# Routed expert layer: the first two expert tiles built from SBUF by 0/1 products, expert table ahead of token table

## The chip, the cores and the metric

One NeuronCore of a Trainium2 chip runs the whole program. The metric is the device time of one execution in microseconds (us), as the median of several runs. Beside it stands one profiled execution, from whose trace all rows below come.

## The reference, cut to what matters

The program is one decoder layer on x of shape 2 x 512 x 128, in float32: causal self-attention with 16 heads, cross-attention over 32 context rows, and a mixture of 8 experts, each of the three on a layer norm of x and added to x. Only the last part is touched:

```
logits = LN(x) @ router_w.T ; e = argmax(logits)          # one of 8 experts for each of 1024 tokens
out    = x + down_w[e] @ (silu(gate_w[e] @ LN(x)) * (up_w[e] @ LN(x)))   # inner width 352
```

## The kernel before

**Stages.** Attention and cross-attention fill the span up to about 128 us. The eight tiles of 128 tokens then leave cross-attention in steps of a software pipeline (steps 2 to 11 of the loops on each engine). Each finished tile t is normalised into `xn3[:, t]` on ScalarE (ACT) and written with its residual `x2` to `rows_dram` by SyncE.

**Routing.** VectorE (DVE) chooses the expert of each token (`choose`), TensorE (PE) counts tokens per expert (`counts`), and DVE gives every token a slot (`slots_first` for the tiles 0 to 4, `slots_second` for the tiles 5 to 7). Slots are grouped in units of 32 that share one expert; four units make an expert tile of 128 slots, and there are NS = 10 expert tiles. Two tables follow. The token table `token_at` says which token stands in each slot (`tokens` on DVE builds 0/1 and index factors, `tokens` on PE multiplies them, and L999 copies the result out). The expert table `unit_expert` says which expert each unit has (L995 to L1003). After that PE issues 11 products on a tile `warm`, whose result nobody reads.

**The expert loop.** For expert tile n the steps are called here as follows, with their functions:

- gather: POOL's indirect DMA of 128 rows of `rows_dram` into `routed[:, n]` (L653), after all of `rows_out` and `token_at`; the scatters of results (L659) stand behind all ten gathers on POOL's queue
- A(n): PE transposes `routed` (`mx_a`, L1423), ACT copies it to `routed_t` (L516)
- B(n): gate and up products (`mx_b`, L1425); each of the four 32-row strips has its own expert. Strip 0 reads the weights in place, strips 1 to 3 read copies in `gate_up_unit`, made by DVE (`copy_gate_up`)
- S(n): ACT's silu (L522); H(n): DVE's product with the up half (L1011)
- C(n): PE's three transposes of `hidden` (L1445 to L1447), and ACT's two copies into `hidden_t` (`mx_c`)
- D(n): the down products (`mx_d`, L1450), then DVE's Y(n), which adds the residual (L1019), and POOL's scatter
- K(n): ACT copies the down weights of strips 1 and 2 to `down_unit[:, n % 2]` (`copy_down`, L532); DVE copies those of strip 3 (`copy_last_down`). The buffers are double, so K(n) first waits for D(n-2): `act.wait_ge(s["y_mm"], n - 1)`. After this wait it loads four offsets from `unit_expert` into registers.

Every engine executes its list in program order. Before, step s of PE is A(s), B(s-1), C(s-2), D(s-3), and step s of ACT is A(s), S(s-1), C(s-2), K(s-2). K(0) and K(1) precede the loop.

Of the kernel before, what the change touches and what calls it, by code (L numbers as in the profile page):

```python
# [30 lines left out]
ALU = mybir.AluOpType  # L31
# [3 lines left out]
P = 128  # L35
# [25 lines left out]
WARM_LATER = 11  # L61
# [22 lines left out]
def decoder_layer(nc, x, ctx_t, w_attn, b_attn_qk, b_attn_v, w_proj, b_proj, wq_t, wk, wv, wo, bo,  # L84
# [4 lines left out]
    with ExitStack() as ctx:  # L89
# [3 lines left out]
        def sem(name):  # L93
# [73 lines left out]
        hidden_t = room[:, o0:o0 + 2 * IC * P].rearrange("p (n c q) -> p n c q", n=2, c=IC)  # L167
        o_sb = sb("o_sb", [P, T])
# [81 lines left out]
            out_done1 out_done2 out_done3 units_counted beyond_found old_slots beyond_chosen  # L250
            shift_known units_placed bm_ready rstd2 rstd3 vg_ready xb_ready
# [26 lines left out]
        STACK_ON_ACT = (0, 2, 4, 5, 6, 7)  # L278

# [73 lines left out]
        def _(act):  # L353
# [158 lines left out]
            def mx_a(n):  # L512
                act.wait_ge(s["routed_tr"], n + 1)
                if n >= 2:
                    act.wait_ge(s["up_mm"], n - 1)
                copy(routed_t[:, n % 2, :], bank(0)[:, 0:P]).then_inc(s["routed_t_ready"], 1)  # L516
# [151 lines left out]
        def _(dve):  # L668
# [108 lines left out]
            def routing_consts():  # L777

                for j in range(0, P, NS * STRIPS):
                    n = min(NS * STRIPS, P - j)  # L780
                    v.tensor_scalar(minus_places[:, j:j + n], unit_index[:, 0:n], -1.0, -float(j), ALU.mult, ALU.add)\
                        .then_inc(s["consts_made"], 1)
                v.tensor_scalar(tiles_at[:], unit_index[:, 0:NS], float(P), BIG, ALU.mult, ALU.add)\
                    .then_inc(s["consts_made"], 1)
                v.tensor_scalar(token_base[:], token_number, token_number[:, 0:1], float(-NT * P), ALU.subtract,
                                ALU.add).then_inc(s["consts_made"], 1)
# [146 lines left out]
            def tokens(lo, hi):  # L933
# [14 lines left out]
                dve.wait_ge(s["place_known"], 1 + (lo > 0))  # L948
# [4 lines left out]
            def slots_second():  # L953
# [7 lines left out]
                    .then_inc(s["units_counted"], 1)  # L961

                v.scalar_tensor_tensor(out=beyond[:], in0=over_t(units_new[:, 0], n), scalar=float(RR), in1=rank,
                                       op0=ALU.mult, op1=ALU.is_le).then_inc(s["beyond_found"], 1)
                dve.wait_ge(s["units_counted"], 1)
                link(v.tensor_tensor(units_new[:, 1], units_so_far[:, 1], units_so_far[:, 0], ALU.subtract))
                v.tensor_tensor_scan(units_end[:, 1 + E:1 + 2 * E], units_new[:, 1], zeros_e[:], units_end[:, E:E + 1],
                                     ALU.add, ALU.add).then_inc(s["units_placed"], 1)
                v.scalar_tensor_tensor(out=slot_e[:, tiles], in0=over_t(old_start, n), scalar=float(RR), in1=rank,
                                       op0=ALU.mult, op1=ALU.add).then_inc(s["old_slots"], 1)  # L970
                dve.wait_ge(s["beyond_found"], 1)
                v.tensor_tensor(beyond[:], beyond[:], chosen_bf[:, tiles], ALU.mult).then_inc(s["beyond_chosen"], 1)
                dve.wait_ge(s["units_placed"], 1)

                v.tensor_tensor(shift[:], start, old_end[:], ALU.subtract).then_inc(s["shift_known"], 1)
                dve.wait_ge(s["old_slots"], 1)
                link(v.tensor_tensor(slot_e[:, tiles], slot_e[:, tiles], chosen_bf[:, tiles], ALU.mult))
                dve.wait_ge(s["beyond_chosen"], 1)
                dve.wait_ge(s["shift_known"], 1)
                link(v.scalar_tensor_tensor(out=beyond[:], in0=beyond[:], scalar=float(RR), in1=over_t(shift[:], n),  # L980
                                            op0=ALU.mult, op1=ALU.mult))
                link(v.tensor_tensor(slot_e[:, tiles], slot_e[:, tiles], beyond[:], ALU.add))
                link(v.tensor_reduce(slot_f[:, tiles], slot_e[:, tiles], AX.X, ALU.add))
                tokens(TA, NT)

            for step in range(2, NT + LN3_LAG):
# [8 lines left out]
            link(v.scalar_tensor_tensor(out=past[:], in0=units_end[:, 1:1 + 2 * E], scalar=token_number[:, 0:1],  # L995
                                        in1=end_weight[:], op0=ALU.is_le, op1=ALU.mult))
            v.tensor_reduce(ends_past[:], past[:], AX.X, ALU.add).then_inc(s["ends_counted"], 1)
            dve.wait_ge(s["tokens_mm"], 1)
            v.tensor_copy(token_at[:], bank(0)[:, 0:NS]).then_inc(s["token_at_ready"], 1)  # L999
            dve.wait_ge(s["units_mm"], 1)  # L1000
            for which, step in ((0, 2 * I), (1, IC * D)):
                v.tensor_scalar(unit_expert[0:1, which, :], bank(4)[0:1, 0:NS * STRIPS], float(E - 1), float(step),  # L1002
                                ALU.min, ALU.mult).then_inc(s["experts_known"], 1)  # L1003
# [28 lines left out]
            def copy_gate_up(n):  # L1032
# [4 lines left out]
                for j, off in list(enumerate(offs))[1:]:  # L1037
# [5 lines left out]
            for n in range(2):  # L1043
                copy_gate_up(n)
                copy_last_down(n)
# [11 lines left out]
        def _(pe):  # L1057
# [250 lines left out]

            def st_e(t):
# [7 lines left out]
            def st_e2(t):  # L1317
# [10 lines left out]
                last.then_inc(s["x2_mm"], 1)  # L1328

            def st_f(t):  # L1330
# [5 lines left out]
                nc.tensor.transpose(bank(2)[:, 0:P], x2[:, t, :], ident).then_inc(s["x2_tr"], 1)  # L1336

# [8 lines left out]
            def counts(batch, lo, hi):  # L1346
# [11 lines left out]
                for t in range(lo):  # L1358
                    add(0, unit_share[:], t)
                    for k in range(hi - lo):  # L1360
                        add(1 + k, ones_bf[:], t)
                pe.wait_ge(s["chosen_ready"], batch + 1)
# [20 lines left out]
            def tokens(lo, hi):  # L1383
# [4 lines left out]
                pe.wait_ge(s["token_parts_ready"], 2 if lo == 0 else 4)  # L1388
# [8 lines left out]
            tokens(0, TA)  # L1397
            counts(1, TA, NT)
            tokens(TA, NT)
# [7 lines left out]
            pe.wait_ge(s["experts_known"], 2)  # L1407
            first_gate_up = {}

            def find_gate_up(n):  # L1410

                first_gate_up[n] = pe.value_load(unit_expert[0:1, 0, STRIPS * n:STRIPS * n + 1],
                                                 min_val=0, max_val=(E - 1) * 2 * I)

            find_gate_up(0)

            def mx_a(n):
                pe.wait_ge(s[f"routed_in{n}"], 16)
                if n == 0:
                    pe.wait_ge(s["token_at_ready"], 1)  # L1420
                if n >= 1:
# [3 lines left out]
            def mx_b(n):  # L1425
# [4 lines left out]
                pe.wait_ge(s["gate_up_copied"], (STRIPS - 1) * (n + 1))  # L1430
# [19 lines left out]
            def mx_d(n):  # L1450
# [3 lines left out]
                pe.wait_ge(s["down_copied"], (STRIPS - 2) * (n + 1))  # L1454
# [74 lines left out]
```

## Time and profile before

| | us |
|---|---|
| median of 3 runs | 187.54 (187.5 to 189.17) |
| the profiled execution | 187.83 |
| its span, first to last instruction | 186.1 |
| mean granted TensorE clock | 0.968 of full speed |

The 1.7 us between the execution's time and its span lie outside the instructions. Busy shares in the profile are shares of the span. "PE" is the matmul part of TensorE, "PEld" its weight loads. A time in a row is a start, counted from the first instruction of the span.

### The profile page before, as it was taken

The numbers are of one execution on the slowest core, as the hardware profiler recorded it, in microseconds if no ns is written. First come the engines' busy times: TensorE is split into PE (matmuls) and PEld (weight loads), VectorE is DVE, ScalarE is ACT, GpSimd is POOL, SyncE is SP. The second block draws the span as 40 slices with busy tenths as digits, with TensorE's granted clock in tenths as the row PEclk, the third lists the DMA queues.
The fourth block names the chain that finished last, engine by engine and source line by source line (L and its number), as shares of the span: only waits on it lengthen the run. The fifth ranks groups of instructions, "written<-read, shape, count | busy, mean of one in ns | idle before, by whom it ended". The sixth has DMA issues, their size and how long they took to land. (4 is left out here: it accounts for less than half of the span.)

```text
span 186.1 us, 4484 instructions
## 1 busy us (share of the span) xinstructions
PE 161.4 (87%) x1430; PEld 87.3 (47%) x1431; DVE 134.1 (72%) x524; ACT 105.6 (57%) x212; POOL 91.0 (49%) x186
## 2 busy tenths in 40 slices
PE   7899798989999999999998969699873999999960
PEld 2375386433444444443443336578662324545540
DVE  1775599888797979797754259887887749797620
ACT  3155657384848484857576634557754334666650
POOL 6275045544444444435348414567772578624342
PEclk9999999999999999999999999999995589999998
DMA  4997583603050405000000089500111033210000
GB/s 123 254 264 249 138 201 121 163 2 114 22 129 5 127 2 131 2 0 7 0 2 0 5 310 434 214 32 28 58 58 60 28 112 84 76 35 18 28 21 12
DMA packets 10835, 17.06 MB, mean 92 GB/s; under 512 B 1858, under 2 KB 8900, under 8 KB 10556
## 3 DMA queue, kind: packets, MB, share of 16 engines
q1 hardware_dynamic: 9596, 14.81, 26.1%
q0 software_dynamic: 800, 1.84, 3.4%
q8 instruction: 12, 0.20, 0.5%
q10 hardware_dynamic: 416, 0.13, 0.3%
q14 instruction: 11, 0.09, 0.2%
HBM read 12.97 MB, written 3.80 MB: 90 GB/s over the span
## 5 line engine op out<-in xcount | busy, mean ns | idle before, releaser
L743 DVE CUSTOM_DVE_ANT_0 scored<-ps,late_keys 128x512 bf16<-128x512 f32 (+3 forms) x128 | 56.5, 487 | 11.0 <-PE ps L1059 10.0
L443 ACT ACTIVATE probs<-ps 128x1024 f32<-128x1024 f32 (+3 forms) x64 | 41.9, 697 | 22.8 <-PE ps L1059 22.5
L618 POOL TENSOR_SCALAR_AFFINE_SELECT probs<-probs 128x256 f32<-128x256 f32 x64 | 26.0, 410 | 38.1 <-ACT probs L443 37.5
L1059 PE MATMUL ps<-ks,qs 72*128 72x512 bf16 (+3 forms) x128 | 33.5, 304 | 3.8 <-DVE mx L743 2.8
L1059 PE MATMUL ps<-qs,ks 74*128 74x512 bf16 (+3 forms) x128 | 26.9, 299 | 0.1
L1059 PE MATMUL ps<-probs,vg 128*32 128x512 f32 (+3 forms) x256 | 23.9, 444 | 0.3 <-POOL probs L618 0.2
L1059 PEld LDWEIGHTS ps<-ks,qs 72*128 72x128 bf16 x128 | 10.1, 97 | 22.0 <-DVE mx L743 17.2
L659 POOL DMA_INDIRECT out<-probs,token_at x10 | 10.1, 1014 | 13.0 <-DVE probs L1019 12.4
L1038 DVE COPY ks<-qs 128x704 f32 x30 | 14.7, 545 | 1.2 <-DVE unit_expert L1002 0.8
L1059 PEld LDWEIGHTS ps<-qs,ks 74*128 74x128 bf16 x128 | 11.8, 98 | 7.0 <-ACT probs L443 1.1
L653 POOL DMA_INDIRECT probs<-rows_dram,token_at x10 | 11.2, 1125 | 7.7 <-DVE token_at L999 5.0
L1059 PE MATMUL ps<-qs,routed_t 128*32 x40 | 13.7, 464 | 0.2 <-issue 0.2
L1059 PE MATMUL ps<-ks,routed_t 128*32 128x352 f32 x120 | 13.8, 464 | 0.0
L637 POOL TENSOR_TENSOR xp<-xe,xs_sum 128x512 f32<-128x512 f32 x8 | 8.4, 1049 | 9.1 <-DVE xs_sum L860 9.1
L1059 PE MATMUL ps<-warm 128*128 128x512 bf16 x24 | 10.4, 612 | 1.7 <-POOL warm L556 1.4
L355 ACT ACTIVATE qs<-ks 128x384 f32 x20 | 9.2, 513 | 3.3 <-DVE unit_expert L1002 3.3
L743 DVE DVE_READ_ACCUMULATOR2_ANT mx<- 128x1 f32 x128 | 10.6, 83 | 0.0
L1059 PE MATMUL ps<-bm_sb,xp_t 128*128 128x128 f32 x64 | 8.8, 280 | 0.7 <-ACT xp_t L355 0.7
L1059 PE MATMUL ps<-ks,probs 128*32 (+1 forms) x60 | 8.4, 276 | 0.9 <-ACT probs L355 0.6
L1011 DVE TENSOR_TENSOR hidden<-ps,act_gate 128x352 f32<-128x352 f32 x10 | 5.2, 523 | 5.5 <-ACT act_gate L522 2.7
L1059 PEld LDWEIGHTS ps<-probs,vg 128*32 128x32 f32 x256 | 5.1, 107 | 8.1 <-issue 5.6
L1059 PE MATMUL ps<-qs,probs 128*32 128x128 f32 (+1 forms) x180 | 8.6, 277 | 0.0
(190 smaller groups left out, 316.1 us busy)
## 6 DMA issues: line engine op xcount, KB each, us to landing
qs<-in_gate_up SPq DMA_DIRECT2D x1, 2816.0 KB, 9.6
qs<-q_parts_dram SPq DMA_DIRECT2D x21, 96.0 KB
ks<-k_parts_dram SPq DMA_DIRECT2D x21, 96.0 KB
ks<-in_down SPq DMA_DIRECT2D x1, 1536.0 KB, 12.8
k_parts_dram<-part SPq DMA_DIRECT2D x4, 256.0 KB, 2.6
rows_dram<-row SPq DMA_DIRECT2D x8, 128.0 KB
q_parts_dram<-part SPq DMA_DIRECT2D x6, 128.0 KB, 2.5
x_sb<-in_x SPq DMA_DIRECT2D x2, 256.0 KB, 4.8
```

The lines of the kernel that those rows point to most:

```text
L355: return nc.scalar.activation(dst, src, ACT.Copy)
L443: nc.scalar.activation(probs[:, kt, 2 * pair:2 * pair + 2, kt * P:T], ps[:, bk:bk + 2, kt * P:T], ACT.Exp, scale=float(DH) ** -0.5).then_i ...
L618: nc.gpsimd.affine_select(out=blk, in_=blk, compare_op=ALU.is_ge, fill=0.0, base=0, pattern=[[0, 2], [1, P]], channel_multiplier=-1)\
L637: nc.gpsimd.tensor_tensor(xp[:, t % 2, :].rearrange("p (h j) -> p h j", h=XH), xe[:, t % 2, :].rearrange("p (h j) -> p h j", h=XH), xs_sum ...
L653: nc.gpsimd.indirect_dma_start(routed[:, n, :], None, rows_dram, bass.IndirectOffsetOnAxis(ap=token_at[:, n:n + 1], axis=0))\
L659: nc.gpsimd.indirect_dma_start(out.rearrange("b t d -> (b t) d"), bass.IndirectOffsetOnAxis(ap=token_at[:, n:n + 1], axis=0), y_sb[:, n % ...
L743: read = v.tensor_tensor_reduce(out=scored[:, u % 2, keys], in0=bank(S_BANK[u % 2])[:, keys], in1=late_keys[:, T - w:T], scale=1.0, scalar ...
L1011: v.tensor_tensor(hidden[:, n % 2, :], bank(3 + n % 2)[:, 0:I], act_gate[:, n % 2, :], ALU.mult)\
L1038: v.tensor_copy(gate_up_unit[:, n % 2, j - 1, :], gate_up_sb[:, bass.ds(off, 2 * I)])\
L1059: return nc.tensor.matmul(o, lhs, rhs, start=start, stop=stop)
```

## The change

Three things are done.

1. **Expert tiles 0 and 1 are built.** DVE compares the 256 slot numbers of these tiles (`slot_places`) with each token's slot `slot_f`, eight times, once per token tile (`one_hots`, 128 x 256 float32 each). PE multiplies `xn3[:, t]` with them and sums over t in bank 6 (`build`). The result is already transposed, so A(0) and A(1) on PE are gone, and ACT copies `routed_t` from bank 6. The gathers of tiles 0 and 1 remain, for the residual in Y(n), but as third and fifth.
2. **The expert table comes first.** `past` and `ends_past` move into `slots_second`; `experts_of_units` runs ahead of the second half of the token table. `at_place` is split into three parts (0 to 1, 2 to 3, 4 to 7). `token_at` is copied out after DVE's first `copy_gate_up`. Of the 11 filler products 5 remain, in two places. ACT takes two of three gate/up copies of tile 0 and one of tile 1, and POOL takes K(0).
3. **New orders in the expert loop.** They are written out by hand on PE and ACT; on DVE the loop stays.

```diff
 ACT:
-            copy_down(0)
+            copy_gate_up(0, 1)
+            mx_a(0)
+            copy_gate_up(0, 2)
+            mx_a(1)
+            copy_gate_up(1, 1)
+            mx_b(0)
             copy_down(1)
-            for step in range(NS + 4):
-                for fn, lag in ((mx_a, 0), (mx_b, 1), (mx_c, 2)):
-                    if 0 <= step - lag < NS:
-                        fn(step - lag)
-                if 2 <= step - 2 < NS:
-                    copy_down(step - 2)
+            mx_b(1)
+            for n in range(NS):
+                mx_c(n)
+                if n + 2 < NS:
+                    mx_a(n + 2)
+                    mx_b(n + 2)
+                    copy_down(n + 2)
 POOL:
+            pool.wait_ge(s["experts_in"], 32)
+            pool.wait_ge(s["experts_known"], 2)
+            offs = tile_offsets(pool, 1, 0, (E - 1) * IC * D)
+            for j in range(1, STRIPS - 1):
+                nc.gpsimd.tensor_copy(down_unit[:, 0, j - 1, :], down_sb[:, bass.ds(offs[j], IC * D)])\
+                    .then_inc(s["down_pool"], 1)
-            for n in range(NS):
+            for n in (2, 3, 0, 4, 1, *range(5, NS)):
                 nc.gpsimd.indirect_dma_start(routed[:, n, :], None, rows_dram,
 DVE:
+            def one_hots(lo, hi):
+                if lo == 0:
+                    dve.wait_ge(s["places_made"], 1)
+                for t in range(lo, hi):
+                    v.tensor_scalar(one_hot[:, t, :], slot_places[:], slot_f[:, t:t + 1], None, ALU.is_equal)\
+                        .then_inc(s["one_hot_ready"], 1)
                 if step == TA + 5:
                     tokens(0, TA)
+                    one_hots(0, TA)
+            at_places(0, 2)
             choose(1, TA, NT)
+            at_places(2, 4)
             slots_second()
+            experts_of_units()
+            dve.wait_ge(s["slot_step"], 9)
+            one_hots(TA, NT)
+            tokens(TA, NT)
+            at_places(4, NT)
...
+            copy_gate_up(0)
+            dve.wait_ge(s["tokens_mm"], 1)
+            v.tensor_copy(token_at[:], bank(0)[:, 0:NS]).then_inc(s["token_at_ready"], 1)
+            copy_gate_up(1)
+            copy_last_down(0)
+            copy_last_down(1)
 PE:
+            def build(lo, hi):
+                if lo == 0:
+                    pe.wait_ge(s["place_known"], 1)
+                for t in range(lo, hi):
+                    pe.wait_ge(s["one_hot_ready"], t + 1)
+                    pe.wait_ge(s["xn3_ready"], t + 1)
+                    last = mm(bank(6)[:, 0:BW], xn3[:, t, :], one_hot[:, t, :], start=(t == 0), stop=(t == NT - 1))
+                if hi == NT:
+                    last.then_inc(s["built_mm"], 1)
 # build(0, 1) at the end of the last st_e2, build(1, 2) at that of the last st_f,
 # build(2, 3) in counts(1) ahead of its wait for the choice
-            tokens(0, TA)
             counts(1, TA, NT)
-            tokens(TA, NT)
+            build(3, TA)
+            tokens(0, 4)
             pe.wait_ge(s["ends_counted"], 1)
             mm(bank(4)[0:1, 0:NS * STRIPS], ends_past[:], ident[:, 0:NS * STRIPS]).then_inc(s["units_mm"], 1)
-            for _ in range(WARM_LATER):
-                mm(bank(2), warm[:, 0:P], warm[:])
+            filler(WARM_UNITS)
+            find_gate_up(0)
+            find_gate_up(1)
+            build(TA, NT)
+            tokens(4, NT)
+            filler(WARM_LAST)
...
-            for step in range(NS + 3):
-                if 1 <= step < NS:
-                    find_gate_up(step)
-                for fn, lag in ((mx_a, 0), (mx_b, 1), (mx_c, 2), (mx_d, 3)):
-                    if 0 <= step - lag < NS:
-                        fn(step - lag)
+            mx_b(0)
+            mx_b(1)
+            mx_c(0)
+            mx_d(0)
+            mx_a(2)
+            mx_c(1)
+            for n in range(2, NS):
+                find_gate_up(n)
+                mx_b(n)
+                if n + 1 < NS:
+                    mx_a(n + 1)
+                if n >= 3:
+                    mx_c(n - 1)
+                if n == 2:
+                    mx_d(1)
+                elif n >= 4:
+                    mx_d(n - 2)
+            mx_d(NS - 2)
+            mx_c(NS - 1)
+            mx_d(NS - 1)
```

## Rows read from the trace of the kernel before

**Rows 1.** The page: busy shares, and the granted clock in 40 slices

```profile
PE 161.4 (87%) x1430; PEld 87.3 (47%) x1431; DVE 134.1 (72%) x524; ACT 105.6 (57%) x212; POOL 91.0 (49%) x186
PEclk9999999999999999999999999999995589999998
```

**Rows 2.** DVE in order of time, routing to the first weight copies

```profile
137.92 0.91 DVE L950 TENSOR_SCALAR at_place<-minus_places,minus_place 128x128 bf16<-128x128 bf16 x5
139.73 0.18 DVE L894 TENSOR_REDUCE logit_max<-ps 128x3 f32<-128x24 f32 x1 [0.49 <-PE ps L1059]
141.27 0.17 DVE L960 TENSOR_SCALAR units_so_far<-ps 128x8 f32<-128x8 f32 x1 [0.50 <-PE ps L1059]
142.95 0.17 DVE L938 TENSOR_SCALAR tile_of<-slot_f 128x3 f32<-128x3 f32 x1
144.57 0.17 DVE L999 CAST token_at<-ps 128x10 int32<-128x10 f32 x1
144.99 0.29 DVE L1002 TENSOR_SCALAR unit_expert<-ps 1x40 int32<-1x40 f32 x2 [0.25 <-PE ps L1059]
146.12 1.50 DVE L1038 COPY ks<-qs 128x704 f32 x3 [0.84 <-DVE unit_expert L1002]
```

**Rows 3.** The ten gathers: duration ns min/median/max, first and last start; their landing

```profile
L653 POOL DMA_INDIRECT probs<-rows_dram,token_at x10: 945/1093/1459, 145.6 to 158.7; - x10
DMA to landing us min/median/max: 2.7/3.0/3.9
```

**Rows 4.** PE and ACT in order of time, into the loop

```profile
127.40 1.02 PE L1059 MATMUL ps<-a_sb,xn_t 128*128 128x512 f32 x2
145.99 1.76 ACT L355 ACTIVATE qs<-ks 128x384 f32 x4 [3.30 <-DVE unit_expert L1002]
150.01 0.28 ACT L355 ACTIVATE routed_t<-ps 128x128 f32<-128x128 f32 x1 [2.26 <-PE ps L1423]
150.43 0.31 PE L1423 MATMUL ps<-cst,probs 128*128 128x128 f32 x1 [0.46 <-ACT routed_t L355]
150.67 0.48 PE L1059 MATMUL ps<-qs,routed_t 128*32 x1
152.25 0.48 PE L1059 MATMUL ps<-qs,routed_t 128*32 x1
```

**Rows 5.** PE in order of time: B(4); B(8), D(6) first and last, B(9)

```profile
160.42 0.48 PE L1059 MATMUL ps<-qs,routed_t 128*32 x1
172.32 0.48 PE L1059 MATMUL ps<-qs,routed_t 128*32 x1
174.12 0.30 PE L1059 MATMUL ps<-ks,probs 128*32 x1
174.70 0.28 PE L1059 MATMUL ps<-qs,probs 96*32 96x128 f32 x3
174.80 0.46 PE L1059 MATMUL ps<-qs,routed_t 128*32 x1
```

**Rows 6.** ACT and DVE in order of time, the last rounds

```profile
176.68 0.55 ACT L355 ACTIVATE probs<-ps 128x256 f32<-128x256 f32 x2 [0.58 <-PE ps L1447]
177.12 0.93 ACT L355 ACTIVATE qs<-ks 128x384 f32 x2
177.96 0.55 ACT L355 ACTIVATE probs<-ps 128x256 f32<-128x256 f32 x2
175.78 0.36 DVE L1029 COPY qs<-ks 128x384 f32 x1 [0.44 <-issue]
180.65 0.29 DVE L1019 TENSOR_TENSOR probs<-ps,probs 128x128 f32<-128x128 f32 x1 [0.94 <-PE ps L1059]
```

**Rows 7.** Stretches: us, busy of PE, PEld, DVE, ACT, POOL, granted clock, DMA share, GB/s

```profile
115.00:118.00 3.00, 1.15 (x11) 0.96 (x10) 2.96 (x11) 0.91 (x2) 2.31 (x3) 1.00 1.01 429
144.00:150.00 6.00, 5.43 (x19) 2.17 (x20) 4.46 (x15) 1.76 (x4) 3.45 (x3) 0.50 0.15 44
152.00:176.00 24.00, 23.31 (x348) 11.49 (x344) 19.59 (x47) 14.95 (x46) 12.32 (x12) 1.00 0.19 54
```

More of the change, by code:

```diff
@@ L60 @@
 WARM_AGAIN = 2
-WARM_LATER = 11
+WARM_UNITS = 3
+WARM_LAST = 2
+BUILT = 2
+BW = BUILT * P
 WARM = 12
@@ L971, in slots_second @@
[L971 to L978, printed above, removed]
@@ L979, in slots_second @@
-                dve.wait_ge(s["shift_known"], 1)
+                                       op0=ALU.mult, op1=ALU.add).then_inc(s["slot_step"], 1)
+                dve.wait_ge(s["slot_step"], 2)
+                v.tensor_tensor(beyond[:], beyond[:], chosen_bf[:, tiles], ALU.mult).then_inc(s["slot_step"], 1)
+                dve.wait_ge(s["slot_step"], 3)
+                v.tensor_tensor(shift[:], start, old_end[:], ALU.subtract).then_inc(s["slot_step"], 1)
+                v.scalar_tensor_tensor(out=past[:], in0=units_end[:, 1:1 + 2 * E], scalar=token_number[:, 0:1],
+                                       in1=end_weight[:], op0=ALU.is_le, op1=ALU.mult).then_inc(s["slot_step"], 1)
@@ L980, in slots_second @@
+                dve.wait_ge(s["slot_step"], 4)
+                v.tensor_tensor(slot_e[:, tiles], slot_e[:, tiles], chosen_bf[:, tiles], ALU.mult)\
+                    .then_inc(s["slot_step"], 1)
+                dve.wait_ge(s["slot_step"], 7)
+                v.tensor_reduce(ends_past[:], past[:], AX.X, ALU.add).then_inc(s["ends_counted"], 1)
+                dve.wait_ge(s["slot_step"], 5)
+                dve.wait_ge(s["slot_step"], 6)
                 link(v.scalar_tensor_tensor(out=beyond[:], in0=beyond[:], scalar=float(RR), in1=over_t(shift[:], n),
@@ L981, in slots_second, with experts_of_units @@
                                             op0=ALU.mult, op1=ALU.mult))
+                dve.wait_ge(s["slot_step"], 8)
                 link(v.tensor_tensor(slot_e[:, tiles], slot_e[:, tiles], beyond[:], ALU.add))
-                link(v.tensor_reduce(slot_f[:, tiles], slot_e[:, tiles], AX.X, ALU.add))
-                tokens(TA, NT)
+                v.tensor_reduce(slot_f[:, tiles], slot_e[:, tiles], AX.X, ALU.add).then_inc(s["slot_step"], 1)
+            def experts_of_units():
+                dve.wait_ge(s["units_mm"], 1)
+                for which, step in ((0, 2 * I), (1, IC * D)):
+                    v.tensor_scalar(unit_expert[0:1, which, :], bank(4)[0:1, 0:NS * STRIPS], float(E - 1), float(step),
+                                    ALU.min, ALU.mult).then_inc(s["experts_known"], 1)
@@ L991, in _ @@
                     tokens(0, TA)
+                    one_hots(0, TA)
+            at_places(0, 2)
             choose(1, TA, NT)
+            at_places(2, 4)
             slots_second()
[L995 to L1003, printed above, removed]
+            experts_of_units()
[3 more added lines that the diff above has]
+            at_places(4, NT)
             def mx_b(n):
@@ L1036, in copy_gate_up @@
                 offs = tile_offsets(dve, 0, n, (E - 1) * 2 * I)
-                for j, off in list(enumerate(offs))[1:]:
+                for j, off in list(enumerate(offs))[1 + gate_up_on_act(n):]:
                     v.tensor_copy(gate_up_unit[:, n % 2, j - 1, :], gate_up_sb[:, bass.ds(off, 2 * I)])\
@@ L1306, in _, with find_gate_up, filler @@
             mm(bank(2)[:, 0:E], centre[:], router_sb[:]).then_inc(s["centred_mm"], 1)
+            first_gate_up = {}
+            def find_gate_up(n):
+                if n == 0:
+                    pe.wait_ge(s["experts_known"], 2)
+                first_gate_up[n] = pe.value_load(unit_expert[0:1, 0, STRIPS * n:STRIPS * n + 1],
+                                                 min_val=0, max_val=(E - 1) * 2 * I)
+            def build(lo, hi):
[7 more added lines that the diff above has]
+                    last.then_inc(s["built_mm"], 1)
+            def filler(n):
+                for _ in range(n):
+                    mm(bank(3), warm[:, 0:P], warm[:])
             def st_e(t):
@@ L1328, in st_e2 @@
                 last.then_inc(s["x2_mm"], 1)
+                if t == NT - 1:
+                    build(0, 1)
             def st_f(t):
@@ L1361, in counts @@
                         add(1 + k, ones_bf[:], t)
+                if batch == 1:
+                    build(2, 3)
                 pe.wait_ge(s["chosen_ready"], batch + 1)
@@ L1429, in mx_b @@
                 pe.wait_ge(s["routed_t_ready"], n + 1)
-                pe.wait_ge(s["gate_up_copied"], (STRIPS - 1) * (n + 1))
+                pe.wait_ge(s["gate_up_act"], sum(gate_up_on_act(k) for k in range(n + 1)))
+                pe.wait_ge(s["gate_up_copied"], sum(STRIPS - 1 - gate_up_on_act(k) for k in range(n + 1)))
                 for start, base, name, free in ((0, 1, "gate_mm", "silu_done"), (I, 3, "up_mm", "hidden_ready")):
```

63 lines of the change are left out of this document (38 added, 25 removed).

## The prediction, made before the kernel was run

> **What bounds the kernel now.** I read the page first, then the trace by stages, then PE, DVE, ACT and POOL in order of time. On the page the reader is to see PE busiest, at 87% of the span, and a hole in its clock late in the span [rows 1]. The hole belongs to routing. DVE works down one chain: choice at 139.73, slots at 141.27, token factors from 142.95, `token_at` at 144.57, `unit_expert` at 144.99 [rows 2]. Behind it stand the gathers: the first is issued at 145.6 and such a DMA lands after 2.7 to 3.9 us [rows 3]. B(0) starts at 150.67 and B(1) at 152.25 [rows 4]; PE has run at half clock (0.50) from 144 to 150 [rows 7].
>
> From tile 3 on PE itself is the bound, with 23.31 of 24 us busy [rows 7]. B(4) starts at 160.42 and B(8) at 172.32, so a tile costs 11.90/4 = 2.98 us [rows 5]. Here ACT is busy 14.95 of 24 us, so it has room, but only as long as nothing blocks its list. From B(9) at 174.80 to the last Y at 180.65 there are 5.85 us [rows 5, 6].
>
> **The start.** (a) Five one-hot compares take the place of five `at_place` instructions, which took 0.91 us together. Compares of 256 floats are not in the trace. The nearest rows are the 128-wide ones, 0.91/5 = 0.18 each, and the 704-wide float copies, 1.50/3 = 0.50 each [rows 2]; I take 0.27, bounds 0.18 and 0.50. That adds 0.4 us, which partly fills DVE's idle 0.49 ahead of the second choice. build(0) now stands on PE ahead of the logits of tile 6, and all products of the last steps queue behind it. A float product of 512 columns took 1.02 us from the start of its first to the end of its second half [rows 4], so one of 256 costs up to 0.51 and somewhat less in a row of such; I take 0.43. I put the second choice at 140.1, 0.4 us late. The two and two `at_place` instructions lie in DVE's idle 0.49 and 0.50 [rows 2] and cost nothing; without that cover they would cost 0.7 us.
>
> (b) `slots_second` takes as long as before (142.95 - 141.27 = 1.7). Its new `past` and `ends_past` feed PE's units product, which stands behind build(3,5), 0.9 us, about as long as DVE needs. So `unit_expert` is ready at 143.7, not 145.3: 1.6 us gained. ACT, which started its first copy 145.99 - 145.28 = 0.7 us after the table, starts at 144.6. The three one-hots end at 144.4, the last build at 145.0.
>
> (c) DVE still has the token factors (0.75 us), four `at_place` (0.7), a register load (0.84 exposed [rows 2], partly hidden here) and one 0.50 copy: B(0) can start at about 147.1, 3.6 us early, and B(1), after the two other DVE copies, at 148.7, 3.5 early. The price is `token_at`, which waits behind DVE's copy: about 147.0 instead of 144.6. Tile 2's rows then land at 147.1 + 0.9 + 3.2 = 151.2. POOL's two copies lie ahead of that, beside nothing that waits.
>
> (d) Then the lead is used up. DVE has two single-strip copies with exposed loads (0.36 + 0.44 each [rows 6]) ahead of H(0): H(0) at 150.1, C(0) 150.7, D(0) 152.0, A(2) 152.7, B(2) 153.4. ACT's order puts K(2) between S(2) and C(1), so D(1) comes at 156.3 and B(3) at 157.2. The same once more gives B(4) at 160.3. Before, B(4) was at 160.42 [rows 5]. The start is worth 0.1 us at B(4), bounds -1.5 and +2.
>
> **The loop: where a new wait stands.** ACT's new order is C(n-2), A(n), S(n), K(n), C(n-1), A(n+1). K(n) waits for D(n-2), since the down buffer is double. PE's round from n = 4 on is B(n), A(n+1), C(n-1), D(n-2). So ACT stands at K(n) until the last product of the round, and C(n-1) and A(n+1) are queued behind it. PE's next instruction is B(n+1), which needs ACT's A(n+1). PE idles meanwhile. Before, K(n) waited for a product one round old and never stood still. K(2) and K(3) are spared, as D(0) and D(1) come ahead of B(2) and B(3); K(4) to K(8) delay B(5) to B(9), five times.
>
> The round then is a closed chain. On PE, B's first product to the end of D: 174.70 + 0.28 - 172.32 = 2.66, and A between B and C 0.15 [rows 5]: 2.81. Then a register load on ACT after the wait: a four-register load fits into 0.44 behind other work (176.68 to 177.12), a load on DVE is exposed by 0.44 with another 0.29 under an add, and 0.7 passed after the table; I take 0.55, bounds 0.40 and 0.75. Then the two copies, 177.96 - 177.12 = 0.84, C's two copies 0.44 [rows 6], A's copy to PE's next product 150.43 - 150.01 = 0.42 [rows 4], and 0.05 for the hop from PE. Sum 2.81 + 2.30 = 5.11, against 2.98: +2.13 per round, five rounds, **+10.7 us**. ACT's own work is not longer; only its place is.
>
> **The tail.** After B(9): C(8), D(7) 2.66, then K(9) 0.60 + 0.84, C(8)'s copies 0.64, D(8) 0.69, C(9) to its end 0.55, its copies 0.59 and 0.14 to PE, D(9) 0.86, Y 0.07: 7.64, against 5.85: **+1.8 us**. POOL's scatters start only behind ten later gathers, but the rounds are long enough to take them.
>
> **The clock.** PE would now idle 2.3 us in every round of 5.1. The trace shows both answers: with PE busy 1.15 of 3 us the clock stayed at 1.00, and it fell in the slice from 139.6 on, in which PE had only tiny products and waits, and stayed at 0.50 through the routing [rows 1, 7]. In the routing, the builds should rather hold it. In the loop a fall at worst doubles PE's 2.8 us for a round. I take half a round for one fall, 1.4, and one such fall; bounds 0 and five falls, 7.
>
> Sum: -0.1 + 10.7 + 1.8 + 1.4 = +13.8. The profiled execution would go from 187.83 to 201.6 (its span from 186.1 to 199.9). That execution stands 0.3 above the median of 187.54, so the forecast is **201.3 us**.
>
> **One rule from the notes.** POOL's issue of a gather took 0.95 to 1.46 us [rows 3], the short ones mostly where DVE had no float copies, and all early gathers now stand beside such copies; up to 0.5 us of that is in the landing above. The Trainium skill (SBUF — State Buffer, in the section on two separate sides) says that a DVE float copy locks GpSimd out of a shared port, so that it cannot write its descriptors; its next section has such a DMA at some 3100 ns instead of 620. The trace agrees in direction but with a ratio of 1.5, not 5. By the page's ratio tile 2's rows would be some 2.5 us late, which is the third rival.
>
> **Rivals.** (1) *The clock falls in most rounds.* For it: an idle 2.3 us in each. Against: the stretch with 38% busy at full clock. Time: 201.3 + four more falls of 1.4 = 207, up to 210. (2) *Faster: the lead of the start survives.* Its place is the wait at K(n): if D(n-2) were done when ACT gets there, the round would stay at PE's 2.8 to 3.0 us, the 3.5 us lead of B(1) would shrink only by the late gathers, and the time would be 184 to 187. It decides where D(n-2) ends before S(n), which the written order of PE excludes from n = 4 on; it speaks against it that nothing in the rows reorders an engine's work. (3) *Gathers starved.* Tile 2's rows land 2.5 us late, B(2) to B(4) move by 2, and the time is 203.5. Against: at most 3.9 us were seen. (4) *The build does not free B(0)*, since DVE's chain or a half clock holds it: three builds and two B at half speed cost up to 3 us more, of which 1 to 2 reach B(4); with the stall of the loop 203.
>
> **How the numbers follow.** The forecast with its sizes has 0.70, the clock 0.17, starved gathers 0.04, a late B(0) 0.04, the lead kept 0.05. The range reaches down by the shortest load (six times 0.15 = 0.9), the better start (1.5), no fall of the clock (1.4) and somewhat shorter hops: 201.3 - 3.8 = 197.5, and, as one round fewer may stall, to 196. Up it takes the clock's rival: 209. Faster by over 1% has 0.05, within 1% 0.03, slower by over 1% 0.92; 1% is about what a measurement of this kernel tells from no change.
>
> **What would show it.** Right: B(0) near 147; B(4) near 160; from B(5) on rounds of about 5 us, in which ACT's K(n) starts 0.5 us after the last product of D(n-2) and PE waits 2.3 us for the copy into `routed_t`; gathers from 148 on; ten Y at intervals of 5. Wrong: rounds of 3 us, K(n) starting right behind S(n), B(4) away from 160 by over 2 us, or a granted clock of 0.5 over much of the loop. The sum is most open in the load after the wait, counted six times, and in the clock.

## The result and the profile after

The changed kernel takes **208.91 us** (median of 4 runs, 206.9 to 209.93), beside 188.25 (187.5 to 189.17, 4 runs) for the kernel before: ratio 1.1091, 95% interval [1.1037, 1.1146]. Forecast were 201.3, range 196 to 209, with 0.92 on slower. The sign and the mechanism held; the likeliest value was 7.6 us too low, and the result lies where the rival of the falling clock stood. It is inside the range by 0.1 us, and that is luck: the range reached so far only because it took in that rival. The profiled execution took 209.93, its span is 208.1, its mean granted clock 0.924.

The page of the changed kernel, against [rows 1]: the busy times of DVE, ACT and POOL have grown by 1.1 us at most, PE's by 9.1, and the granted clock is low over the last fifth of the span.

```profile
PE 170.5 (82%) x1439; PEld 92.5 (44%) x1439; DVE 134.9 (65%) x530; ACT 106.5 (51%) x213; POOL 92.1 (44%) x188
PEclk9999999999999999999999999999699976787555
```

**The wait.** The waits of the changed kernel from 140 to 208 us (engine, line, waited for: us in total, times, longest). The first row is K(4) to K(9) on ACT. The second is PE: 0.97 at B(4), and 2.15 or 2.16 at each of B(5) to B(9), whose copy into `routed_t` is queued behind K.

```profile
ACT qs L366 <- PE ps L1121: 17.5, 6, 3.5
...
PE ps L1121 <- ACT routed_t L366: 11.8, 6, 2.2
```

One such round on ACT and PE, in order of time. D(2)'s last group starts at 163.96 and is over at 164.24; K(4) starts at 164.73; C(3)'s and A(5)'s copies follow it, and B(5) starts at 166.39. Before, K(8) started at 177.12 right behind C(8)'s copies, with no wait [rows 6].

```profile
163.96 0.28 PE L1121 MATMUL ps<-qs,probs 96*32 96x128 f32 x3
164.73 0.94 ACT L366 ACTIVATE qs<-ks 128x384 f32 x2 [1.93 <-PE ps L1121]
165.57 0.53 ACT L366 ACTIVATE probs<-ps 128x256 f32<-128x256 f32 x2
165.99 0.27 ACT L366 ACTIVATE routed_t<-ps 128x128 f32<-128x128 f32 x1
166.39 0.79 PE L1121 MATMUL ps<-qs,routed_t 128*32 x1 [2.15 <-ACT routed_t L366]
```

**The rounds.** PE, the first product of B(0), B(4) and B(9), and the last Y on DVE. B(5) to B(9) follow at intervals of 4.92, 6.38, 6.51, 6.51 and 6.50 us, where [rows 5] have 2.98; the 0.79 of the row above, against 0.48 in [rows 5], shows a slower clock.

```profile
149.07 0.48 PE L1121 MATMUL ps<-qs,routed_t 128*32 x1 [0.33 <-DVE ks L1097]
161.47 0.48 PE L1121 MATMUL ps<-qs,routed_t 128*32 x1 [0.97 <-ACT routed_t L366]
192.29 0.48 PE L1121 MATMUL ps<-qs,routed_t 128*32 x1 [2.16 <-ACT routed_t L366]
202.72 0.29 DVE L1078 TENSOR_TENSOR probs<-ps,probs 128x128 f32<-128x128 f32 x1 [2.77 <-PE ps L1121]
```

Stretches of the changed kernel (us, busy of PE, PEld, DVE, ACT, POOL, granted clock, DMA share, GB/s): the pause ahead of the last builds, the builds, the first long round, the stalled loop, the tail. The first long round is still nearly at full clock; from 164 to 198 the mean was 0.73. Between its two levels, 1.00 and 0.50, that is about half of the time at 0.50 (an estimate from the mean).

```profile
144.00:145.00 1.00, 0.00 (x0) 0.00 (x0) 0.93 (x5) 0.53 (x1) 0.77 (x2) 1.00 0.00 0
146.00:149.00 3.00, 2.75 (x14) 1.29 (x13) 1.10 (x4) 1.28 (x4) 0.01 (x1) 0.50 0.00 0
161.50:166.40 4.90, 2.75 (x45) 1.41 (x46) 3.33 (x10) 2.00 (x6) 3.89 (x4) 0.97 0.31 83
164.00:198.00 34.00, 21.32 (x231) 9.87 (x219) 11.27 (x29) 11.34 (x34) 7.66 (x8) 0.73 0.06 18
192.30:203.00 10.70, 7.65 (x94) 4.38 (x94) 1.75 (x5) 2.38 (x7) 1.96 (x2) 0.55 0.04 14
```

**The start.** DVE and PE of the changed kernel, routing to the first weight copies, against [rows 2]. The second choice is at 139.94, `unit_expert` at 143.15. Then PE stands still for 1.44 us ahead of its last builds. The row names DVE's one-hots, but the last of them is over at 144.21, and the builds start at 145.19, behind two register loads. The builds take 2.49 us, and `token_at` waits for the products queued behind them.

```profile
139.94 0.18 DVE L933 TENSOR_REDUCE logit_max<-ps 128x3 f32<-128x24 f32 x1
143.15 0.28 DVE L1036 TENSOR_SCALAR unit_expert<-ps 1x40 int32<-1x40 f32 x2
143.36 0.85 DVE L1044 TENSOR_SCALAR probs<-slot_places,slot_f 128x256 f32<-128x256 f32 x3
145.19 2.49 PE L1121 MATMUL ps<-probs,row 128*128 128x256 f32 x6 [1.44 <-DVE probs L1044]
147.91 0.17 DVE L1104 CAST token_at<-ps 128x10 int32<-128x10 f32 x1 [1.57 <-PE ps L1121]
```

**Where the 22 us went.** From its B(4) on, each step of the profiled execution can be set against the forecast. The full-clock values in the third column come from the third experiment below, which keeps the wait and holds the clock.

| | forecast | measured | how |
|---|---|---|---|
| start, to B(4) | -0.1 | +1.05 | 161.47 - 160.42 |
| wait, B(4) to B(9) | +10.7 | +10.2 | 5 x 4.92 = 24.6, less 174.80 - 160.42 = 14.38 |
| wait, tail | +1.8 | +1.8 | 7.63 less 5.85 |
| clock | +1.4 | +9.0 | loop 30.82 - 24.6 = 6.2; tail 10.43 - 7.63 = 2.8 |
| sum, to the last Y | +13.8 | +22.07 | 202.72 - 180.65 |

This execution was the longest of the four, so it shows the clock's part at its largest.

### The profile page after: what moved, and what is told of

The parts are those of the page before. It is cut to its first block and busy times, and to the rows that moved or that the text cites. A ratio compares the mean times of both kernels' runs of the same rounds, so it can differ in the third digit from the quotient of the medians.

```text
span 208.1 us, 4528 instructions
## 1 busy us (share of the span) xinstructions
PE 170.5 (82%) x1439; PEld 92.5 (44%) x1439; DVE 134.9 (65%) x530; ACT 106.5 (51%) x213; POOL 92.1 (44%) x188
## 5 line engine op out<-in xcount | busy, mean ns | idle before, releaser
L1121 PE MATMUL ps<-qs,routed_t 128*32 x40 | 17.1, 563 | 12.7 <-ACT routed_t L366 11.8
L693 POOL DMA_INDIRECT out<-probs,token_at x10 | 10.2, 1024 | 31.2 <-DVE probs L1078 30.6
L366 ACT ACTIVATE qs<-ks 128x384 f32 x18 | 8.4, 515 | 17.5 <-PE ps L1121 17.5
L1121 PE MATMUL ps<-ks,routed_t 128*32 128x352 f32 x120 | 17.3, 566 | 0.0
L1121 PE MATMUL ps<-ks,probs 128*32 (+1 forms) x60 | 11.4, 342 | 4.6 <-ACT probs L366 4.6
L1121 PEld LDWEIGHTS ps<-qs,routed_t 128*32 128x32 f32 x40 | 4.0, 119 | 20.3 <-issue 20.3
L1097 DVE COPY ks<-qs 128x704 f32 x27 | 12.7, 521 | 0.3 <-issue 0.3
L1121 PE MATMUL ps<-qs,probs 128*32 128x128 f32 (+1 forms) x180 | 11.5, 342 | 0.0
L1121 PEld LDWEIGHTS ps<-ks,probs 128*32 128x32 f32 (+1 forms) x60 | 7.2, 136 | 7.9 <-issue 7.7
L536 ACT ACTIVATE act_gate<-ps 128x352 f32<-128x352 f32 x10 | 4.6, 462 | 10.8 <-PE ps L1121 10.8
## 6 DMA issues: line engine op xcount, KB each, us to landing
ks<-in_down SPq DMA_DIRECT2D x1, 1536.0 KB, 12.5
```

The costliest lines, as they stand in the source:

```text
L366: return nc.scalar.activation(dst, src, ACT.Copy)
L536: nc.scalar.activation(act_gate[:, n % 2, :], bank(1 + n % 2)[:, 0:I], ACT.Silu)\
L693: nc.gpsimd.indirect_dma_start(out.rearrange("b t d -> (b t) d"), bass.IndirectOffsetOnAxis(ap=token_at[:, n:n + 1], axis=0), y_sb[:, n % ...
L1097: v.tensor_copy(gate_up_unit[:, n % 2, j - 1, :], gate_up_sb[:, bass.ds(off, 2 * I)])\
L1121: return nc.tensor.matmul(o, lhs, rhs, start=start, stop=stop)
```

## The experiments

Times after these edits are medians, ratios stand against runs of the kernel before on the same chip. Where two traces are compared by position, the second choice on DVE is the zero, as the stages ahead of it end up to 1.7 us later in some executions.

### 1. K(n) one place later in ScalarE's list

```diff
                 if n + 2 < NS:
                     mx_a(n + 2)
                     mx_b(n + 2)
-                    copy_down(n + 2)
+                if 2 <= n + 1 < NS:
+                    copy_down(n + 1)
```

> The changed kernel with ScalarE's down copies K one place later in its list, K(n+1) behind S(n+2), so that each waits for a product one round old. Theory of the wait (K(n) waits for the round's last product, and C and A are queued behind it): rounds of 2.9 to 3.1 us from B(4) on, clock at full speed in the loop, tail 5.9 to 6.5 us, 187 to 190 us in all. Rival, the late gathers and the new order on TensorE are the cause: rounds stay above 4 us, over 198 us. Rival, the clock falls for another reason: rounds of 3 us only in part, clock under 0.9 in the loop, 193 to 200 us.

Measured: 188.54 us (187.68 to 192.02, 10 runs); ratio 1.0029 [0.9987, 1.0071]. The whole loss of the changed kernel is gone with one line, and so is the low clock: 1.00 from 152 to 176. ACT and PE of this kernel in one round: K(n) follows S(n+1) with no wait, and B to B is 3.0 to 3.1 us. What PE still waits for is a DVE copy, for 0.24 us.

```profile
165.97 0.46 ACT L536 ACTIVATE act_gate<-ps 128x352 f32<-128x352 f32 x1 [1.19 <-PE ps L1122]
166.40 0.94 ACT L366 ACTIVATE qs<-ks 128x384 f32 x2
167.25 0.53 ACT L366 ACTIVATE probs<-ps 128x256 f32<-128x256 f32 x2
167.66 0.27 ACT L366 ACTIVATE routed_t<-ps 128x128 f32<-128x128 f32 x1
168.13 0.48 PE L1122 MATMUL ps<-qs,routed_t 128*32 x1 [0.24 <-DVE ks L1098]
```

### 2. The kernel before, with only K(n) one place earlier

```diff
             for step in range(NS + 4):
                 for fn, lag in ((mx_a, 0), (mx_b, 1), (mx_c, 2)):
+                    if fn == mx_c and 2 <= step - 1 < NS:
+                        copy_down(step - 1)
                     if 0 <= step - lag < NS:
                         fn(step - lag)
-                if 2 <= step - 2 < NS:
-                    copy_down(step - 2)
```

> The kernel before with nothing changed but K(n) one place earlier on ScalarE, between S(n) and C(n-1). Theory of the wait: K(n) again stands at the last product of the round, but only C(n-1) is queued behind it, the copy of A for the next B is already done; C's copies then come 1.9 us after D, PE has B to do meanwhile (1.6 us to its next C), so each round loses 0.3 to 0.5 us: 190 to 192 us. Rival (the place of K on ScalarE does not matter by itself, the new TensorE order does): 188 us, no change.

Measured: 197.17 us (196.96 to 198.72, 4 runs); ratio 1.0521 [1.0458, 1.0584]. So the wait costs in the old kernel too, with nothing built. The size was missed by 5 to 7 us. I had counted on B to cover the wait, as A(n+1) is no longer queued behind it. But another chain closes. C has a single PSUM bank, so the transposes of the next C wait for the copies of this one, and those now stand behind K. ACT and PE of this kernel in order of time:

```profile
157.68 0.94 ACT L355 ACTIVATE qs<-ks 128x384 f32 x2 [1.82 <-PE ps L1059]
158.52 0.52 ACT L355 ACTIVATE probs<-ps 128x256 f32<-128x256 f32 x2
159.19 0.30 PE L1445 MATMUL ps<-cst,hidden 128*128 128x128 f32 x1 [0.20 <-ACT probs L355]
160.16 0.29 PE L1059 MATMUL ps<-ks,probs 128*32 x1 [0.45 <-issue]
160.74 0.28 PE L1059 MATMUL ps<-qs,probs 96*32 96x128 f32 x3
161.50 0.94 ACT L355 ACTIVATE qs<-ks 128x384 f32 x2 [1.95 <-PE ps L1059]
```

The period is read from it, with 161.02 as the end of D: K 0.84, C's copies to the next transpose 159.19 - 158.52 = 0.67, transposes and PE's register load 0.97, D 161.02 - 160.16 = 0.86, load and hop to the next K 0.48: 3.82. The rounds from B(3) to B(8) in the trace are 3.76 to 3.97.

### 3. The wait kept, the clock held

Seven products on the tile `warm`, which nobody reads, stand where PE would idle.

```diff
                 elif n >= 4:
                     mx_d(n - 2)
+                    for _ in range(7):
+                        mm(bank(3 + (n + 1) % 2), warm[:, 0:P], warm[:])
```

> The changed kernel with seven filler products behind each D(n-2) of the loop from tile 4 on, in TensorE's idle 2.15 us. Separates the wait from the clock. If the clock's part is as read from the trace (rounds 6.5 against 4.9 us, tail 10.4 against 7.6): clock at full speed in the loop, rounds 4.9 to 5.1 us, 200 to 202 us. If the longer rounds come from something else than the clock: no change from 209 us, or slower by the fillers.

Measured: 201.0 us (199.72 to 201.86, 4 runs); ratio 1.0681 [1.0626, 1.0736]. The rounds are 4.92 throughout. One of them on ACT, with the B on PE in it: K(n) still waits 1.93 us, PE's gap is filled but for 0.53, and the granted clock is 1.00 where it was 0.73.

```profile
165.71 0.94 ACT L366 ACTIVATE qs<-ks 128x384 f32 x2 [1.93 <-PE ps L1121]
167.37 0.48 PE L1121 MATMUL ps<-qs,routed_t 128*32 x1 [0.53 <-ACT routed_t L366]
```

The stretch of the stalled loop (columns as above):

```profile
164.00:198.00 34.00, 26.90 (x340) 12.95 (x338) 12.58 (x32) 11.87 (x36) 10.53 (x11) 1.00 0.07 23
```

By the medians the loss splits into 208.91 - 201.0 = 7.9 us of clock and some 13 us that are there at full clock, of which 12 are the wait by the table above.

### 4. The register load ahead of the wait

```diff
+                offs = tile_offsets(act, 1, n, (E - 1) * IC * D)
                 if n >= 2:
                     act.wait_ge(s["y_mm"], n - 1)
-                offs = tile_offsets(act, 1, n, (E - 1) * IC * D)
```

> The changed kernel with K's register load ahead of its wait for D(n-2), not behind it. Theory: 0.49 us pass from the end of D to K's first copy, of which about 0.4 are the load, six times: 2 to 3 us less, 206 to 207 us, and K starts 0.1 us after D. Rival, the 0.49 us are the way of the signal from TensorE: no change, 209 us.

Measured: 203.68 us (198.4 to 207.79, 5 runs); ratio 1.087 [1.0808, 1.0931]. In the profiled execution the round is 4.59 us, so the load behind the wait costs 4.92 - 4.59 = 0.33 per round, not the 0.55 that I had put into the sum; K(n)'s wait shrank from 1.93 to 1.60.

```profile
165.53 0.48 PE L1121 MATMUL ps<-qs,routed_t 128*32 x1 [1.81 <-ACT routed_t L366]
168.45 0.94 ACT L366 ACTIVATE qs<-ks 128x384 f32 x2 [1.60 <-PE ps L1121]
```

In that round D ends at 168.30, and K starts 0.15 us later, not 0.49.

The median was missed by 2 to 3 us. The times of the five runs were 198.4, 200.59, 203.68, 204.54 and 207.79 at mean granted clocks of 0.996, 0.988, 0.957, 0.948 and 0.917: the lower the clock, the longer the run, over 9 us for one and the same program. Even the shortest is slower than the kernel before. Only the 198.4 was profiled, so that the others differ in nothing but the clock is not shown. A load that is 0.33 shorter six times is worth 2.0 us at full clock; the rest of the gain over 208.91 goes with the clock.

### 5. Register loads of B(0) and B(1) behind the last builds

On top of the first experiment:

```diff
             filler(WARM_UNITS)
+            build(TA, NT)
             find_gate_up(0)
             find_gate_up(1)
-            build(TA, NT)
             tokens(4, NT)
```

> The kernel of e1 (K one place later) with TensorE's two register loads (find_gate_up 0 and 1) behind the three last builds, not ahead of them. Theory: the loads hold TensorE for 1.3 to 1.4 us while the one-hots are ready, and in that pause the clock falls. So the builds start 1.2 us after the expert table, not 1.9; B(0) comes 1 to 2 us earlier against the second choice of experts (9.1 us before), and the clock stays up. What of it reaches the end depends on B(2), which waits for the gathers: 186 to 188 us. Rival, the half clock in the routing comes from something else: the builds still take 2.3 to 2.8 us, no change from e1.

Measured: 187.63 us (186.69 to 189.1, 12 runs); ratio 0.9985 [0.9948, 1.0022]. PE and DVE of this kernel: the builds follow the fillers with no pause and take 1.56 us, `token_at` comes 146.12 - 139.71 = 6.4 us behind the second choice instead of 8.0.

```profile
139.71 0.18 DVE L934 TENSOR_REDUCE logit_max<-ps 128x3 f32<-128x24 f32 x1
143.50 1.56 PE L1122 MATMUL ps<-probs,row 128*128 128x256 f32 x6
146.12 0.17 DVE L1105 CAST token_at<-ps 128x10 int32<-128x10 f32 x1
```

The clock was 1.00 from 140 to 150, where the first experiment had builds of 2.77 us behind a pause of 1.34. The medians of the two differ by 0.9 us. B(0) is now 6.8 us behind the second choice, where 7.1 to 8.1 were expected, 4.2 earlier than in the kernel before (10.94), and yet the ratio shows no gain. Half of the lead is used up by B(2), where the prediction's step (d) has it go, and half of the rest in the later rounds: A(2) is at 151.37, B(2) at 152.25, which is 12.5 behind the second choice against 14.70 before, and B(4) at 158.36 is 18.7 behind, against 20.69, so that 2.0 us of lead are left. From there its rounds take (173.54 - 158.36)/5 = 3.04 us, those of the kernel before 14.38/5 = 2.88, and at the last Y 1.0 us of lead is left (39.9 against 40.9 behind the second choice).

### 6. The lists reordered

On top of the fifth: on ACT S(n), A(n+1), C(n-1), K(n-1), with K's register load ahead of its wait; on PE the load for the next B right behind A(n+1), and A(2) ahead of D(0) (this last move is left out of the cut below).

```diff
 ACT:
-            for n in range(NS):
-                mx_c(n)
-                if n + 2 < NS:
-                    mx_a(n + 2)
-                    mx_b(n + 2)
-                if 2 <= n + 1 < NS:
-                    copy_down(n + 1)
+            mx_c(0)
+            mx_a(2)
+            mx_c(1)
+            for n in range(2, NS):
+                mx_b(n)
+                if n + 1 < NS:
+                    mx_a(n + 1)
+                if n >= 3:
+                    mx_c(n - 1)
+                    copy_down(n - 1)
+            copy_down(NS - 1)
+            mx_c(NS - 1)
 PE:
...
+            find_gate_up(2)
             for n in range(2, NS):
-                find_gate_up(n)
                 mx_b(n)
                 if n + 1 < NS:
                     mx_a(n + 1)
+                    find_gate_up(n + 1)
...
```

> The kernel of e5 with shorter queues in the loop: on ScalarE S(n), A(n+1), C(n-1), K(n-1), with K's register load ahead of its wait; on TensorE A(2) ahead of D(0), and the register load of B(n+1) behind A(n+1). Theory (what stands ahead of a needed copy sets the round): A's copy is ready 1.6 us after B starts, TensorE never waits, rounds 2.7 to 2.9 us against 3.0 in e1; B(2) 0.5 to 1 us earlier; 183 to 186 us, faster than the kernel before. Rival, VectorE or the gathers become the bound: rounds stay at 3.0 us, 186 to 188 us.

Measured: **185.9 us** (184.97 to 186.91, 6 runs); ratio 0.9875 [0.9821, 0.9928], faster than both kernels, and 1.3% below the kernel before. From B(4) on the rounds are 2.63 to 2.84 us instead of 3.0. B(2) was expected 0.5 to 1 us earlier than in the fifth, and that was missed: it is 12.9 us behind the second choice, against 12.5. PE of this kernel: A(2), which now waits for its rows, as the first gather stands behind `token_at`; then the loop's stretch, in which DVE has become busier (19.01 of 24 us, 17.29 in the fifth).

```profile
152.08 0.33 PE L1517 MATMUL ps<-cst,probs 128*128 128x128 f32 x1 [0.63 <-DMA probs<-rows_dram,token_at]
```

Its stretch of the loop:

```profile
152.00:176.00 24.00, 21.83 (x352) 11.75 (x352) 19.01 (x46) 16.13 (x48) 16.32 (x15) 1.00 0.25 70
```

### 7. Only C queued behind K

The changed kernel, with ACT in the order S(n), A(n+1), K(n), C(n-1). The wait at K(n) for D(n-2) is the same; A(n+1) has been taken from behind it.

```diff
...
+            for n in range(3, NS):
+                mx_b(n)
+                if n + 1 < NS:
+                    mx_a(n + 1)
+                copy_down(n)
+                mx_c(n - 1)
+            mx_c(NS - 1)
```

> The changed kernel with the copy A(n+1) ahead of K(n) on ScalarE, so that only the copy C(n-1) is queued behind K. Tells what the wait costs by what stands behind it. The round is then the chain D, K, C's copies, C, D, as in e2 (3.83 us there), without B and A in it: rounds of 3.8 to 4.0 us at full clock, 194 to 198 us. If the wait itself, whatever is behind it, made the round: 4.9 us or more, over 200 us.

Measured: 196.31 us (195.18 to 197.87, 4 runs); ratio 1.0442 [1.0367, 1.0517]. From B(4) on the rounds are 3.76 to 3.95. ACT waits at K as long as before and PE stands only 0.4 us ahead of B, for DVE's copy:

```profile
170.88 0.48 PE L1128 MATMUL ps<-qs,routed_t 128*32 x1 [0.40 <-DVE ks L1104]
170.96 0.94 ACT L366 ACTIVATE qs<-ks 128x384 f32 x2 [1.95 <-PE ps L1128]
```

Experiments 1, 7 and 3 are a series with the same work, but for the products in the third that nobody reads: K waits for a product one round old, 3.0 us; K waits 1.9 us with C behind it, 3.9 us; with C and A behind it, 4.92 us. The wait itself has nearly one length; what is queued behind it sets its price.

### 8. The same lists without the built tiles

The kernel before, with only the loop's lists of the sixth:

```diff
 ACT, copy_down: the register load ahead of the wait
-                for fn, lag in ((mx_a, 0), (mx_b, 1), (mx_c, 2)):
+                for fn, lag in ((mx_b, 1), (mx_a, 0), (mx_c, 2)):
 PE:
-                if 1 <= step < NS:
-                    find_gate_up(step)
-                for fn, lag in ((mx_a, 0), (mx_b, 1), (mx_c, 2), (mx_d, 3)):
+                for fn, lag in ((mx_b, 1), (mx_a, 0), (mx_c, 2), (mx_d, 3)):
                     if 0 <= step - lag < NS:
                         fn(step - lag)
+                    if fn == mx_a and 1 <= step < NS:
+                        find_gate_up(step)
```

> The kernel before with only the loop's lists of the last version: on ScalarE S(n) ahead of A(n+1), K's register load ahead of its wait; on PE B(n) ahead of A(n+1), and its register load for the next tile behind A(n+1). No built tiles, no earlier expert table. Theory: the 1.25% of that version comes from the loop's order and not from the built tiles, so that rounds are 2.68 here too instead of 2.98 (0.3 by some 7 rounds = 2 us less), B(0) stays where it was (10.9 us behind the second choice), and the time is 185.5 to 186.5. Rival: the built tiles give half or more of the gain, since the start of B(0) and B(1) 1 to 2 us earlier takes DVE's copies out of the way of the first rounds; then the time is 187 to 187.7, with rounds of 2.9 to 3.0 in the first half of the loop.

Measured: **185.9 us** (185.02 to 186.7, 6 runs); ratio 0.9859 [0.9809, 0.991]. It is as fast as the sixth, so the gain of 1.3% is that of the lists, and the built tiles and the early expert table bring nothing that these medians can tell. The two traces show where their lead goes. Behind the second choice, B(4) is at 17.6 us in the sixth and at 19.1 here, B(9) at 31.3 and 32.1, the last Y at 37.7 and 38.0. The sixth has rounds of 2.72 in the mean against 2.61, and 6.45 us from B(9) to the last Y against 5.86; in that tail its D(8) waits 0.8 us for K(8), with C(9) behind it on PE. The built tiles with the tail of this list were not run. PE of this kernel: B(0), then the B of two later rounds, 2.64 apart, and its stretch to be set against the last of [rows 7]:

```profile
150.61 0.48 PE L1059 MATMUL ps<-qs,routed_t 128*32 x1 [0.45 <-ACT routed_t L355]
...
162.58 0.46 PE L1059 MATMUL ps<-qs,routed_t 128*32 x1
...
165.22 0.46 PE L1059 MATMUL ps<-qs,routed_t 128*32 x1
```

Its stretch of the loop:

```profile
152.00:176.00 24.00, 23.42 (x376) 12.94 (x375) 20.46 (x49) 17.07 (x50) 14.69 (x14) 1.00 0.20 60
```

One expectation was missed: B(0) did not stay at 10.9 us behind the second choice but came at 150.61 - 140.91 = 9.7. Only 0.3 of these 1.2 us can come from the list, in which A(1) no longer stands between A(0) and B(0). A(0) itself, which stands behind the fillers on PE, came 8.9 us behind the choice instead of 9.8, and its duration shows the clock: 0.33 us against 0.42. From 8.25 to 9.25 us behind the choice the granted clock was 1.00 here and 0.50 in the kernel before. A(0) of the kernel before and of this one:

```profile
149.56 0.42 PE L1423 MATMUL ps<-cst,probs 128*128 128x128 f32 x1
...
149.83 0.33 PE L1423 MATMUL ps<-cst,probs 128*128 128x128 f32 x1
```

## Why the prediction was right in its mechanism and low in its size

**The loop (right, and shown).** K(n) starts 0.49 us after the last product of D(n-2) (forecast 0.5), PE waits 2.15 (forecast 2.3), the round at full clock is 4.92 (forecast 5.11). The largest part of the 0.19 of difference is between D and K: the sum has 0.55 for the load and 0.05 for the hop, 0.60 together, and 0.49 was measured. By experiment 4 the load is 0.33 of it, so that the load was put too high and the hop too low. Experiment 1 removes the wait and with it all of the loss. The Trainium skill (TensorE: Matmul & The Clock Gate, in the section on the array of 16 tiles) says that ScalarE works strictly first in, first out; the traces agree, as no copy passed a waiting K in any round of the changed kernel or of experiments 2, 3, 4 and 7.

**The tail (right).** At full clock it measured 7.63 (experiment 3) for a forecast of 7.64. That it fits to 0.01 is luck: K(9) started 0.49 after D(7), not 0.60, and C(9) 0.80 after D(8), not 0.69. The same experiment shows that the 2.8 us more in the changed kernel are the clock's.

**The clock (the step that failed).** The forecast took "half a round for one fall, 1.4, and one such fall". There was not one fall but a low clock over most of the stalled loop, 0.73 from 164 to 198 and 0.55 in the tail, worth 9.0 us in the profiled execution and 7.9 by the medians. That is the first rival, to which I gave 0.17 with a time of 207 to 210, and one of the signs of being wrong that the prediction names. What misled me was one stretch, 1.15 of 3 us busy at full clock [rows 7]; in the loop the pauses recur in every round. Recurring pauses alone do not decide it either: experiment 4 paused 1.81 us in each round and held 1.00 from 161 to 190 in its profiled execution. With pauses of 2.15 us all four runs had a low clock (means of 0.924 to 0.94); what decides between the two is open. The bound of 7 us for five falls was too low as well, since the tail runs at the low clock too.

**The start (mis-sized by 1.2 us).** The choice (140.1 forecast, 139.94 measured), the compares (0.27 each, 0.28), `unit_expert` (143.7, 143.15) and ACT's first copy (144.6, 144.47) came as written or earlier. Missed was the end of the builds: 145.0 forecast, 147.68 measured. Two register loads stand on PE's list between `unit_expert` and the last builds, and the prediction did not count them there. With them PE paused 1.44 us, the granted clock stood at 0.50 behind it, and the builds took 2.49. B(0) came at 149.07 instead of 147.1 and `token_at` at 147.91 instead of 147.0. Experiment 5 moves the loads, and both the pause and the low clock are gone: B(0) is 6.8 us behind the second choice, where the forecast had 7.0. But the pause does not always bring the low clock. The last builds of experiments 4 and 7, whose lists have the loads in the old place:

```profile
145.55 1.53 PE L1121 MATMUL ps<-probs,row 128*128 128x256 f32 x6 [1.35 <-DVE probs L1044]
...
144.87 1.53 PE L1128 MATMUL ps<-probs,row 128*128 128x256 f32 x6 [1.34 <-DVE probs L1051]
```

There B(0) is 8.1 us behind the second choice; in the three traces with the low clock it is 9.1 (the changed kernel), 9.4 and 8.8 (experiments 1 and 3). So the loads cost 1.3 us, and the low clock, where it came, 0.7 to 1.2 more. This is nearly the fourth rival: its half clock was there in the measured execution, but the register loads, which no rival named, cost more.

**The lead that is used up (right, from the late start on).** B(2), B(3) and B(4) came 1.0 to 1.3 us after their forecasts, as B(0) and `token_at` were late. Against the kernel before, B(1) was 2.2 us early against the second choice, B(2) 0.2, and B(4) 0.8 late. Experiment 8 says it for better lists: without the built tiles the time is the same.

**Gathers starved (refuted).** The ten gathers of the changed kernel, issue durations and landing, stand level with [rows 3]; their issue time and landing are 0.03 and 0.2 us longer in the median. Tile 2's gather started at 148.99 and landed 3.3 us later, at 152.3, and A(2) started at 153.64 behind D(0), with no wait for its rows. It was not 2.5 us late, as the rival has it.

```profile
L687 POOL DMA_INDIRECT probs<-rows_dram,token_at x10: 946/1123/1493, 149.0 to 162.4; - x10
DMA to landing us min/median/max: 2.7/3.2/4.0
...
153.64 0.33 PE L1511 MATMUL ps<-cst,probs 128*128 128x128 f32 x1
```

**What bounded the kernel before (partly wrong).** I wrote that PE itself was the bound, from 23.31 busy of 24 us. Experiment 8 does the same products in rounds of 2.64 instead of 2.98 and shows almost the same busy time, 23.42 of 24 us, but with 376 products in it instead of 348. A matmul that waits in a short gap still lies beside the modelled end of the one before it. The count of products in a stretch says how close PE is to its bound; the busy share did not. What each of the three moves in the lists gave (A behind B, the load behind A, K's load ahead of its wait) was not separated.

## What to carry to other kernels

In an order written by hand, place each instruction that waits for a buffer so that the instruction which frees it is a round old, and price the wait by what stands behind it on its engine, not by its own length: the same 1.9 us cost 0.9 or 1.9 us per round here. Count register loads as instructions that hold their engine, and put them behind the work that does not need them. If a new wait makes TensorE pause in every round, price the slow clock as a case of its own and not as one fall: with pauses of 2.15 us in 4.92 all four runs had it, with 1.81 us in 4.59 three of five were clearly under full clock.

## What the runs showed of the hardware that I had not expected

- With the same pauses the clock was not the same from run to run. In experiment 4, PE paused 1.81 us in each round of 4.59 in the profiled execution, and five runs had mean granted clocks from 0.917 to 0.996. Which of them a run gets was not settled.
- The same holds for one pause. The six half-products of the last builds took 1.56 us with no pause ahead of them (experiments 5 and 6). Behind a pause of 1.34 to 1.44 us they took 2.49, 2.77 and 2.28 in the changed kernel and experiments 1 and 3, but 1.53 in experiments 4 and 7.
- A register load behind a wait held ACT for 0.33 us per round; two on PE ahead of the last builds put B(0) 1.3 us later.
- DVE's `minus_place`, an operation on 128x3 floats, took 0.41 to 0.42 us in the seven traces in which POOL's weight copy runs beside it, and 0.16 in the three without that copy. In the changed kernel POOL's copies ran from 144.23 on for 0.98 us, and its row is:

```profile
144.33 0.42 DVE L978 SCALAR_TENSOR_TENSOR minus_place<-tile_of,slot_f 128x3 f32<-128x3 f32 x1
```
